# Single copies of the first scale and shift, keys loaded apart, and values in other PSUM banks

**Trace summary.** The page is one execution under the profiler, slowest core; times in us unless marked ns, Lnnn a source line. Parts: engine busy times, 40 slices in busy tenths (PEclk is TensorE's granted clock), DMA queues, the critical chain, the costliest instruction groups (busy, mean ns, idle before and its releaser), DMA issues.

```text
span 134.4 us, 3265 instructions; the slowest of 8 cores (132.9 to 134.4 us)
## 1 busy us (share of the span) xinstructions
PE 123.1 (92%) x1262; PEld 107.8 (80%) x1262; DVE 83.3 (62%) x170; ACT 78.7 (59%) x146; POOL 67.9 (51%) x94
## 2 busy tenths in 40 slices
PE   7979999999669999999999999899499899999990
PEld 6878857897357898999999699687379779989990
DVE  0622699472998544578575696887996427960223
ACT  3000898996736789923559967506337986218800
POOL 4200249726494176774695002008999043967590
PEclk9999999999977999999999999999869999999999
DMA  3699999999300400404000000002000000004002
GB/s 108 140 276 311 301 318 283 290 289 324 143 2 10 154 0 0 155 21 149 0 0 5 0 0 5 0 7 74 5 0 0 0 5 2 0 0 132 29 0 78
DMA packets 5623, 12.15 MB, mean 90 GB/s; under 512 B 584, under 2 KB 3432, under 8 KB 5608
## 3 DMA queue, kind: packets, MB, share of 16 engines
q1 hardware_dynamic: 5608, 11.94, 29.4%
HBM read 11.40 MB, written 0.54 MB: 89 GB/s over the span
## 4 chain that ended last, share of the span: by engine, by line
PE 55%; issue 14%; DVE 13%; ACT 8%; DMA 5%; POOL 3%; SPq 1%; ACTq 0%; DVEq 0%; POOLq 0%
PE b_hid L395 9%; PE b_mlp L636 6%; PE b_att L561 6%; DMA stage<-in_pieces 5%; PE b_hid L399 4%; PE b_att L568 4%; PE b_mlp L645 4%; PE b_att L580 3%; PE b_turn L595 3%; PE b_hid L387 3%; PE b_att L387 3%; DVE kheads L906 2%; PE b_turn L406 2%; DVE htlo L971 2%; ACT probt L724 1%
## 5 line engine op out<-in xcount | busy, mean ns | idle before, releaser
L755 ACT ACTIVATE hid<-b_hid,consts 128x256 f32<-128x256 f32 x32 | 13.4, 470 | 8.0 <-PE b_hid L399 6.2
L1054 POOL TENSOR_TENSOR htlo<-hid,hthi 128x256 fp32r<-128x256 f32 x16 | 11.5, 738 | 11.2 <-ACT hthi L761 11.2
L718 ACT ACTIVATE prob<-prob 128x512 f32<-128x512 f32 x16 | 9.5, 628 | 4.9 <-DVE prob L918 4.9
L561 PE MATMUL b_att<-kheads,qt 64*64 64x256 f32 x128 | 9.7, 431 | 2.4 <-DVE kheads L906 2.0
L699 ACT ACTIVATE kt<-b_att,consts 128x256 f32<-128x256 f32 x6 | 2.5, 467 | 16.0 <-PE b_att L387 11.8
L971 DVE TENSOR_TENSOR htlo<-hid,hthi 128x512 fp32r<-128x512 f32 x8 | 6.9, 867 | 7.7 <-ACT hthi L761 7.7
L1019 POOL TENSOR_TENSOR rstd0B<-var_eps0B,minus_half 128x2 f32<-128x2 f32 x2 | 1.4, 697 | 20.1 <-DVE var_eps0B L867 20.1
L724 ACT ACTIVATE probt<-b_att 128x512 f32<-128x512 f32 x16 | 8.6, 601 | 4.0 <-PE b_att L568 3.9
L911 DVE TENSOR_REDUCE top<-b_att 128x16 f32<-128x1024 f32 x8 | 9.7, 1212 | 1.3 <-PE b_att L561 1.3
L918 DVE TENSOR_TENSOR prob<-b_att,top 128x512 f32<-128x512 f32 x16 | 10.3, 681 | 0.1
L761 ACT ACTIVATE hthi<-hid 128x512 fp32r<-128x512 f32 x16 | 10.0, 632 | 0.4
(11 more groups left out here) (160 smaller groups left out, 365.0 us busy)
## 6 DMA issues: line engine op xcount, KB each, us to landing
stage<-in_pieces SPq DMA_DIRECT2D x8, 512.0 KB, 13.6
ring<-in_pieces SPq DMA_DIRECT2D x5, 512.0 KB, 21.7
wvo<-in_pieces SPq DMA_DIRECT2D x2, 512.0 KB, 15.0
gate<-gates_dram SPq DMA_DIRECT2D x8, 128.0 KB, 3.2
row<-in_rows SPq DMA_DIRECT2D x1, 640.0 KB, 17.0
stage<-in_pieces SPq DMA_DIRECT2D x2, 256.0 KB, 5.7
wqk<-in_pieces SPq DMA_DIRECT2D x1, 512.0 KB, 7.1
xinA<-in_x SPq DMA_DIRECT2D x1, 256.0 KB, 3.0
```

The costliest lines, as they stand in the source:

```text
L561: mm = pe.matmul(att(t, r)[64 * j:64 * j + 64, c * HT * S:(c + 1) * HT * S], qt[rows_, c, b], kheads[rows_, c, :, b], start=not masked, st ...
L755: act.activation(hid[:, jp % 2, e, :], b_hid[jp % 2][:, e * G:(e + 1) * G], ACT.Gelu, bias=c_(f"b1{u.layer}", 2 * jp + e)).then_inc(s["h_f ...
L1054: op = pool.tensor_tensor(ht[1][:, j, :], hid[:, jp % 2, e], raw(ht[0][:, j, :]), ALU.subtract)
```

**Timings so far.**

- median of 3 runs: 137.24 us (136.0 to 137.29)
- the profiled execution's own time: 136.18 us, span of its slowest core 134.4 us
- TensorE busy (PE): 123.1 us, 92% of the span
- VectorE (DVE), ScalarE (ACT), GpSimd (POOL) busy: 83.3, 78.7, 67.9 us
- chain that ended last: PE 55%, issue 14%, DVE 13%, ACT 8%, DMA 5%, POOL 3%
- DMA: 12.15 MB in 5623 packets; 3432 of 512 B to 2 KB

**Task.**

```python
# layer 0
scale, shift = split(cond @ w_adaln1.T + b_adaln1)
n = layernorm(x) * (1 + scale) + shift
q, k, v = n @ wq.T + bq, n @ wk.T + bk, n @ wv.T + bv
attn = softmax(where(mask, -inf, q @ k.T / 4))
x = x + (attn @ v) @ wo.T + bo
scale, shift = split(cond @ w_adaln2.T + b_adaln2)
n = layernorm(x) * (1 + scale) + shift
x = x + gelu(n @ w1.T + b1) @ w2.T + b2
# layer 1
sh_msa, sc_msa, g_msa, sh_mlp, sc_mlp, g_mlp = split(silu(cond) @ Wc + bc)
n = layernorm(x) * (1 + sc_msa) + sh_msa
q, k, v = n @ Wq + bq, n @ Wk + bk, n @ Wv + bv
x = x + g_msa * (softmax(q @ k.T / 16) @ v @ Wo + bo)
n = layernorm(x) * (1 + sc_mlp) + sh_mlp
x = x + g_mlp * (gelu(n @ W1 + b1) @ W2 + b2)
```

**Modification.** The condition is no longer repeated 8 times in the products of the first scale and shift. The weights of these two, and the query and key weights of layer 0, are laid out in memory with each half contiguous in a partition's row (2 KB instead of two strips of 1 KB); keys and queries of layer 0 are loaded by two transfers, keys first, each with its semaphore. The second run of filler products has 6 instead of 16. The values of A0 go into the bank `b_mlp`, those of A1 and B1 into `b_turn`, and the waits follow the banks: the second scores no longer wait for the values to be read, while `adaptive("ada2")` and some turns of the normed rows and products of the attention output now do. In B1, keys and queries come ahead of values.

```diff
--- before.py
+++ after.py
@@ -86,7 +86,7 @@
 ROWS_EACH = 32
-COPIES = 8
+COPIES = 1
 SCALE_AT = {(0, 0): ("ada1", 0), (0, 1): ("ada2", 0), (1, 0): ("c0", 2), (1, 1): ("c2", 0)}
 SHIFT_AT = {(0, 0): ("ada1", 2), (0, 1): ("ada2", 2), (1, 0): ("c0", 0), (1, 1): ("c1", 2)}
@@ -129,7 +129,7 @@
             return {**held, "w1": [sb(f"w1{l}{h}", [P, 2, C, MLP // 2], F32R) for h in ("hi", "lo")],
                     "w2": [sb(f"w2{l}{h}", [P, HC, H], F32R) for h in ("hi", "lo")]}
-        whole = {n: sb(f"w{n}", [P, C, 2 * H]) for n in WHOLE}
+        whole = {n: sb(f"w{n}", [P, 2, C, H] if n == "qk0" else [P, C, 2 * H]) for n in WHOLE}
         weights = [split_weights(0)]
@@ -205,7 +205,7 @@
             return b_hid[1][:, :] if u is B0 else att(1, 0)
         def values_bank(u):
-            return b_mlp[:, :] if u is B0 else att(1, 1)
+            return b_turn[:, :] if u.layer else b_mlp[:, :]
         def mlp_out(u, t):
@@ -218,7 +218,7 @@
             k_mm q_mm v_mm k_done q_done kheads_act kheads_dve vpairs_done score_mm topped shifted exp_done
             pt_mm pt_done pv_mm inv_done y_done y_turned y_taken wo_mm gate_bias0 base0 gated0 res0
             w1_mm h_f32 h_hi h_lo_pool h_lo_dve w2_mm gate_bias1 base1 gated1 res1""".split()
-        names += [f"in_{n}" for n in PIECES] + ["in_scale", "in_shift"]
+        names += [f"in_{n}" for n in PIECES] + ["in_scale", "in_shift", "in_k0", "in_q0"]
         s = {n: ctx.enter_context(nc.semaphore(f"s_{n}")) for n in names}
         def await_unit(eng, name, u, per=1, k=1):
@@ -268,6 +268,8 @@
             return ap.bitcast(F32)
         def staged(name):
+            if name == "qk0":
+                return whole[name][:, :, :, :].rearrange("p h c n -> p (h c n)")
             if name in WHOLE:
                 return whole[name][:, :, :].rearrange("p c n -> p (c n)")
             if name in EARLY:
@@ -332,8 +334,13 @@
             def load_first(half, name):
-                sp.dma_start(by_half(staged(SOON))[:, :, half * H:(half + 1) * H],
-                             by_half(pieces[PIECES.index(SOON)])[:, :, half * H:(half + 1) * H]).then_inc(s[name], 16)
+                sp.dma_start(by_half(staged(SOON))[:, half, :], by_half(pieces[PIECES.index(SOON)])[:, half, :])\
+                  .then_inc(s[name], 16)
+            def load_keys_or_queries(half, name):
+                sp.dma_start(by_half(staged("qk0"))[:, half, :], by_half(pieces[PIECES.index("qk0")])[:, half, :])\
+                  .then_inc(s[name], 16)
             def gates_out():
@@ -365,7 +372,8 @@
             load_x(0)
             sp.dma_start(consts[:, :], consts_in).then_inc(s["const_in"], 16)
-            load_first(0, "in_scale"); load_first(1, "in_shift"); load_piece("qk0"); load_piece("vo0"); load_x(1)
+            load_first(0, "in_scale"); load_first(1, "in_shift"); load_keys_or_queries(1, "in_k0")
+            load_keys_or_queries(0, "in_q0"); load_piece("vo0"); load_x(1)
             for at in MASK_ROWS:
                 sp.dma_start(mask8[at, :], mask).then_inc(s["mask_in"], 16)
             load_piece("ada2"); load_piece("w10a")
@@ -415,10 +423,11 @@
             def chunk_products(bk, first, number):
-                w = by_half(staged(SOON))
+                w = staged(SOON).rearrange("p (h c n) -> p h c n", h=2, c=C)
                 for j in range(first, first + number):
                     for k in range(C):
-                        mm = pe.matmul(bk[:, j * COPIES * B:(j + 1) * COPIES * B], w[:, k, j * P:(j + 1) * P],
+                        mm = pe.matmul(bk[:, j * COPIES * B:(j + 1) * COPIES * B],
+                                       w[:, j // C, k, j % C * P:(j % C + 1) * P],
                                        cond[:, k, 0:B].unsqueeze(1).broadcast_to([P, COPIES, B]),
                                        start=(k == 0), stop=(k == C - 1))
                 return mm
@@ -441,6 +450,7 @@
                     pe.wait_ge(s["const_in"], 16)
                     pe.wait_ge(s["scale_read"], 1)
+                    await_unit(pe, "vpairs_done", A0, per=2, k=2)
                 else:
                     pe.wait_ge(s["silu"], 1)
@@ -463,6 +473,10 @@
                 await_unit(pe, f"xn{w}", u, per=T, k=T)
                 pe.wait_ge(s["const_in"], 16)
                 at = TURNS.index((w, u))
+                if (w, u) == (0, B1):
+                    await_unit(pe, "vpairs_done", A1, per=2, k=2)
+                if (w, u) in ((1, A1), (1, B1)):
+                    await_unit(pe, "vpairs_done", B1, per=2, k=2)
                 if at:
                     pe.wait_ge(s["scaled"], at)
@@ -472,7 +486,7 @@
             def keys_or_queries(u, which, bk, done):
                 if u.layer in PLAIN:
-                    pe.wait_ge(s[f"in_qk{u.layer}"], 16)
+                    pe.wait_ge(s["in_k0" if which else "in_q0"], 16)
                     await_unit(pe, "mod0", u)
                 else:
                     await_lo(pe, f"qk{u.layer}")
@@ -480,7 +494,7 @@
                 for c in range(C):
                     a, o = which * H + c * P, bk[:, c * G:(c + 1) * G]
                     if u.layer in PLAIN:
-                        mm = whole_product(o, C, lambda k: whole[f"qk{u.layer}"][:, k, a:a + P],
+                        mm = whole_product(o, C, lambda k: whole["qk0"][:, which, k, c * P:(c + 1) * P],
                                            lambda k: mod[0][u.stream][:, k, :])
                     else:
                         w = weights[u.layer]["qk"]
@@ -504,13 +518,15 @@
                 keys_or_queries(u, 0, queries_bank(u), "q_mm")
             def values(u):
+                if u.layer:
+                    pe.wait_ge(s["scaled"], TURNS.index((0, u)) + 1)
+                    if u is B1:
+                        pe.wait_ge(s["gated0"], 1)
+                else:
+                    pe.wait_ge(s["scale_read"], 1)
                 if u is B0:
-                    pe.wait_ge(s["scale_read"], 1)
                     pe.wait_ge(s["ada_read"], 1)
-                else:
-                    await_last(pe, "y_taken", u, per=T)
+                    await_unit(pe, "vpairs_done", A0, per=2, k=2)
                 pe.wait_ge(s[f"in_vo{u.layer}"], 16)
                 await_unit(pe, "mod0", u)
                 for g in range(GB):
@@ -531,7 +547,6 @@
                         await_unit(pe, "k_done", u, per=C, k=C)
                     else:
                         await_unit(pe, "q_done", u, per=C, k=C)
-                        await_unit(pe, "vpairs_done", u, per=2, k=2)
                 await_last(pe, "y_taken", u, per=T, k=t + 1)
                 for r in range(RT):
                     rows_ = slice(64 * r, 64 * r + 2)
@@ -548,9 +563,6 @@
                     await_last(pe, "y_taken", u, per=T, k=1)
                 else:
-                    if u is not B0:
-                        await_unit(pe, "vpairs_done", u, per=2, k=2)
                     await_last(pe, "y_taken", u, per=T)
                 masked = u.layer == 0
                 for c in range(C):
@@ -590,6 +602,8 @@
                 if t == 0:
                     pe.wait_ge(s["scaled"], TURNS.index((1, u)))
+                    if u.layer:
+                        await_unit(pe, "vpairs_done", u, per=2, k=2)
                 await_unit(pe, "y_taken", u, per=T, k=t + 1)
                 for k in range(C):
                     mm = pe.matmul(b_turn[:, t * H:(t + 1) * H], ytf[:, k, t * P:(t + 1) * P],
@@ -648,7 +662,7 @@
                     if u is B1 or t == T - 1:
                         mm.then_inc(s["w2_mm"], 1)
-            warm_up(34); turn_normed(0, A0); first_scale(); first_shift(); warm_up(16); keys(A0); queries(A0)
+            warm_up(34); turn_normed(0, A0); first_scale(); first_shift(); warm_up(6); keys(A0); queries(A0)
             values(A0); turn_normed(0, B0); mask_product(0, A0); scores(0, A0); adaptive("ada2"); mask_product(1, A0)
             scores(1, A0); keys(B0); queries(B0); turn_probs(0, 0, A0); turn_probs(0, 1, A0); turn_probs(1, 0, A0)
             turn_probs(1, 1, A0); turn_rows("ada2"); weighted(0, A0); weighted(1, A0); turn_y(0, A0); values(B0)
@@ -662,8 +676,8 @@
             mlp_out_hi(0, B0); mlp_out_hi(1, B0); hidden(3, B0); keys(A1); queries(A1); values(A1); scores(0, A1)
             mlp_out_hi(2, B0); scores(1, A1); mlp_out_hi(3, B0); mlp_out_lo(B0); turn_probs(0, 0, A1)
             turn_probs(0, 1, A1); turn_probs(1, 0, A1); turn_probs(1, 1, A1); weighted(0, A1); weighted(1, A1)
-            turn_normed(0, B1); turn_y(0, A1); turn_y(1, A1); attention_out(0, A1); attention_out(1, A1); values(B1)
-            keys(B1); queries(B1); turn_normed(1, A1); scores(0, B1); scores(1, B1); hidden(0, A1)
+            turn_normed(0, B1); turn_y(0, A1); turn_y(1, A1); attention_out(0, A1); attention_out(1, A1); keys(B1)
+            queries(B1); values(B1); turn_normed(1, A1); scores(0, B1); scores(1, B1); hidden(0, A1)
```

(2 more changed lines are left out.)

**Forecast.** Loads were taken to order the start, and TensorE, busy most of the span, to carry the gain of about 1.4 us there to the end; layer 1 adds nothing: 135.8 us, range 134.3 to 137.6.

**After the run.** Run time went up by 8.1%.

The kernel after takes 147.13 us (median of 5 runs, 146.68 to 148.69) against 137.24 us (136.0 to 138.29, 5 runs): ratio 1.0808, 95% interval 1.074 to 1.0876. It is 8% slower. The profiled execution took 147.05 us.

A forecast was written before the change was run, and what follows sets the result against it.

The forecast's parts named there:

- dropping the copies saves perhaps 0.1 us: First scale and shift products: single copies save only about 0.1 us, since each product still loads its weights.
- The rival: Before the keys: fewer fillers, shorter products drop TensorE's clock; first 16 products take twice 3.72 us, 139.7 us; slower: 0.13.
- The gain at the start: Start of layer 0: fewer fillers and an earlier mask bring keys and key heads about 1.4 us earlier.
- The slow stretch of the loads: Transfers at 3.2 to 6.0 us, about 100 to 140 GB/s: 2 KB rows land shift and mask 1 to 2 us sooner.
- TensorE carries it to the end: After the start: TensorE, busy most of the span, carries the gain of about 1.4 us to the kernel's end.
- Layer 1: B1's scores wait for key heads on VectorE, so earlier keys gain nothing; the wait on values falls into idle time.

**Why the prediction was wrong.**

The prediction was 135.8 us, faster; the kernel took 147.13 us.

**The main cause: single copies.** In the kernel before, the condition taken once instead of 8 times, nothing else touched, gave 147.92 us against 136.68; with the 8 copies put back and all the rest of the change kept, the kernel took 137.02 us, ratio 1.0003. With single copies the granted clock of TensorE falls from 1.00 (2.4 GHz) to 0.81 on whole pairs of cores, in the profiles some 3 to 6 us after the first keys begin, in the dense products on real data, and stays below 1.00 to the end. In the runs of the kernel after, the cores so hit have a median span of 144.55 us (26 cores), the others 133.55 us (14 cores); the slowest core is the time. On core 5, the slowest of the profile before and after, the first MLP products went from 296 to 322 ns each, the attention output's from 391 to 442 ns, and TensorE's busy time from 123.1 to 135.7 us, 1.8 us of it in keys and queries that ran in part at 0.50.

The value of 0.81 is neither 0.50 nor 1.00, the two levels (1.2 and 2.4 GHz) at which the other cores' rows stand. The Trainium skill, "TensorE: Matmul & The Clock Gate", section "Seeing it yourself", tells of a peak-current limiter that takes a die to 13/16 of the clock, 1.95 GHz, when three of its cores run dense products. The 0.81 here agrees with 13/16; the unit does not: here it was always a pair, and in the profile after cores 2 and 3 had a mean clock of 0.83 while cores 0 and 1 of the same die had 0.98 and 0.99. Nor was the dense work of all eight cores enough: the kernel before was free of the fall in 36 of 38 runs. No run shows what sets the 0.81.

**The step "dropping the copies saves perhaps 0.1 us" failed.** Its own sum was near: the shift's products went from 1.10 to 1.04 us. But the copies were not only waste. What follows on them was left out of the sum, and nothing in the one profile of before showed it: there no core was at 0.81.

**The rival had the right engine and one right trigger, and the wrong level and size.** The way to a slower kernel was told as the clock's lower level before the keys, from fewer fillers and shorter products, costing 2.5 us, 139.7 us in all. Of its two triggers the products count, by their 8 columns in place of 64 and hardly by their length (1.04 against 1.10 us). The fillers do not bring the 0.81: 6 in place of 16 in the kernel before gave 137.16 us and no such fall, and 16 put back into the kernel after gave 147.67 us. The fall that counts was to 0.81, less deep than to 0.50 but lasting some 130 us instead of a few.

The fall to 0.50 around the keys that the rival told of did occur as well, on single cores. In the profile after, core 0 was at 0.50 from about 10.3 to 17 us and ended at 135.9 us, 2.7 us behind its neighbour, which is the size that was estimated; core 5 was at 0.50 from about 11.3 to 14.6 us and took 5.56 us instead of 3.72 for its keys and queries. With the 8 copies put back and the 6 fillers kept, one core had it in the profiled run, ended at 137.4 us where the others ended at 132.4 to 134.6, and the run took 139.45 us. In the profiles it stands on 9 of the 48 cores of the six kernels with single copies or fewer than 16 fillers, and on none of the 16 cores of the two kernels with 16 fillers and 8 copies; with one profile of each kernel, which of the two brings it stays open.

**The gain at the start was right for the keys and the mask.** About 1.4 us was forecast; on core 5 the keys came 1.17 us and the mask 1.18 us earlier. The slow stretch of the loads ended near 4.8 us instead of 6.0. The 2 KB rows were to bring this, but no run changed them alone. That stretch had been read as about 100 to 140 GB/s; its slices show 77 to 178.

**The step "TensorE carries it to the end" failed too.** The gain was to reach the key heads in full and be carried on from there. With 8 copies put back and core 1 at full clock, the mask came 1.08 us earlier there, but the key heads on VectorE only 0.20 us (16.24 against 16.44 us) and the first scores of A0 0.44 us, because VectorE next waits for stream B's x, which had come in during the wait for the mask before. Then five of the eight cores waited 1.13 to 2.30 us on ScalarE for the second load of MLP weights ahead of the exponents, where before one did, for 0.35 us. The weighted values of core 1 began at 26.55 us against 26.50. The wait moved from one load to the next in the queue. So with the copies left at 8, the rest of the change was worth nothing clear of the noise (ratio 1.0003, interval 0.9958 to 1.0048), not 1%.

**Layer 1 was right.** With keys ahead of values the turn of A1's normed rows waits 1.55 us for the values to be read, and the scores of B1 start at 94.51 us against 94.46 (8 copies, core 1): both follow the key heads on VectorE, which end at 94.41 and 94.35 us, so the wait for the values fell into idle time, as was told.

**What stays open** is why the narrow products bring the fall. Eight float32 products of the same weights with 64 columns, put behind them in place of the 6 zero fillers, left the fall in 3 of 10 runs instead of all; 16 zero fillers, which are as long (1.94 against 1.98 us), did not help. Whether their data, their type or their shape makes the difference was not tried, no run measures a current, and products that are narrow without being ahead of a dense stretch were not tried.

**What to carry to other kernels.**

Work ahead of a dense stretch that looks wasted may hold the clock: drop it alone first, look at the granted clock of every core and not only at the products' lengths, and repeat the run, since two executions in 38 of the kernel before showed the same fall. And when the first transfer of a queue is made faster, follow the next ones in line: here, on the core that was followed, x of stream B and the MLP weights took the gain back within 15 us.

**What was not expected of the hardware.**

- A granted clock of 0.81 that, once there, lasted to the end of a 145 us kernel (mean 0.81 in each of the stretches 20 to 60, 60 to 100 and 100 to 134 us of core 5), with TensorE 93% busy; the kernel before, 92% busy, did so without it in 36 of 38 executions.
- It came to pairs of cores and never to one of a pair, in 51 pairs over all kernels of this study.
- Fillers on zeros and float32 products on real data, about as long, are not the same to it: 16 zero fillers behind the narrow products left 21 of 24 pairs at 0.81, 8 wide products on real data 4 of 40. The Trainium skill, "TensorE: Matmul & The Clock Gate", section "Seeing it yourself", says that the limiter depends on the data and that zeros don't trip it. No run here has zeros in the dense stretch itself, so none can show that; what they show is that zeros ahead of it did not keep the fall away.
